# New orders of work on four engines in six fused attention and feed-forward layers

## The diff under test

The orders in `slot` of GpSimd, ScalarE, VectorE and TensorE are replaced. Some steps are cut into two or three so that others can stand between them: the logarithm and the exponential of the norm's guess, the three instructions of the root, maximum and subtraction of the softmax, reciprocal and product of the output, first gate and other gates and factors. An item's work is now laid over two slots in the program instead of three. The floor under the squared norms was a `tensor_scalar` with a constant; now the sums are written beside a constant, which GpSimd sets once, and a reduction takes the maximum of each pair.

```diff
@@ gpsimd
+            nc.gpsimd.memset(sums[:, :, 1], NORM_FLOOR).then_inc(floor_set, 1)
...
             def slot(s):
-                if 1 <= s <= ITEMS:
-                    apply_norms(s - 1, 2)
-                    add_turned(s - 1, 3)
-                    apply_norms(s - 1, 3)
-                    next_rotation(s - 1)
                 if s < ITEMS:
                     add_turned(s, 0)
                     add_turned(s, 1)
                     apply_norms(s, 0)
                     apply_norms(s, 1)
                     add_turned(s, 2)
+                    add_turned(s, 3)
+                    apply_norms(s, 2)
+                    apply_norms(s, 3)
+                    next_rotation(s)
@@ vector
-                nc.vector.tensor_reduce(nrm[:, 0, pair(p)],
+                nc.vector.tensor_reduce(sums[:, pair(p), 0],
                                         sq[:, 2 * p:2 * p + 2, :].rearrange("p k (h d) -> p (k h) d", d=HD), AX.X, ALU.add).then_inc(norm_done, 1)
...
-                nc.vector.tensor_scalar(nrm[:, 0, at], nrm[:, 0, at], NORM_FLOOR, None, ALU.max).then_inc(norm_floored, 1)
+                nc.vector.tensor_reduce(nrm[:, 0, at], sums[:, at, :], AX.X, ALU.max).then_inc(norm_floored, 1)
```

More of the change, by code:

```diff
@@ L735, in build_layers @@
         lns = sb("lns", [P, NUN * UH])
+        sums = sb("sums", [P, NUN * UH, 2])
         lnv = sb("lnv", [P, P])
@@ L768, in build_layers @@
         g_ready, h_ready, gelu_ready, hid_ready, y2_ready = sem("gates_ready"), sem("factors_ready"), sem("gelu_ready"), sem("gated"), sem("ffn_ready")
+        floor_set = sem("floor_set")
         xt_ready, last_var, last_guessed, finished, stored = (
@@ L846, in slot @@
                     add_turned(s, 2)
-            for s in range(ITEMS + 2):
+                    add_turned(s, 3)
+                    apply_norms(s, 2)
+                    apply_norms(s, 3)
+                    next_rotation(s)
+            for s in range(ITEMS + 1):
                 slot(s)
@@ L858, in square, with log_norms @@
                 nc.scalar.activation(sq[:, u, :], rawb[:, u % 2, :], ACT.Square).then_inc(squared, 1)
+            count = {}
+            def log_norms(s, p):
+                at = pair(p)
+                act.wait_ge(norm_floored, NG * s + p + 1)
+                count["log", p] = step.then(nc.scalar.activation(lns[:, at], nrm[:, 0, at], ACT.Ln, scale=LN_SCALE))
             def guess_norms(s, p):
                 at = pair(p)
-                act.wait_ge(norm_floored, NG * s + p + 1)
-                step.then_wait(nc.scalar.activation(lns[:, at], nrm[:, 0, at], ACT.Ln, scale=LN_SCALE))
+                step.wait(count["log", p])
                 nc.scalar.activation(nrm[:, 2, at], lns[:, at], ACT.Exp, scale=-0.5, bias=lift[:]).then_inc(norm_guessed, 1)
@@ L875, in guess_deviation, with square_deviation @@
                 nc.scalar.activation(rstd[:], lnv[:], ACT.Exp, scale=-0.5).then_inc(rstd_guessed, 1)
+            def square_deviation(s):
                 act.wait_ge(rstd_guessed, s + 1)
@@ L920, in slot @@
             def slot(s):
[L921 to L961, removed]
@@ L962, in slot @@
-                if 1 <= s <= ITEMS:
-                    probs(s - 1, 0)
                 if s < ITEMS:
                     square(s, 0)
-                if 1 <= s <= ITEMS:
+                if s >= 1:
+                    probs(s - 1, 1)
                     copy_pT(s - 1, 0)
-            for s in range(ITEMS + 2):
+                if s < ITEMS:
+                    square(s, 1)
+                if s >= 1:
+                    copy_pT(s - 1, 1)
+                if s < ITEMS:
+                    log_norms(s, 0)
+                    guess_norms(s, 0)
+                    square(s, 2)
@@ new lines, in slot @@
+                if s >= 1:
+                    copy_oT(s - 1, 0)
+                if s < ITEMS:
+                    square(s, 3)
+                if s >= 1:
+                    copy_oT(s - 1, 1)
+                if s < ITEMS:
+                    log_norms(s, 1)
+                if s >= 1:
+                    square_deviations(s - 1)
+                if s < ITEMS:
+                    guess_norms(s, 1)
+                    copy_qk(s, 0)
+                if s >= 1:
+                    guess_deviation(s - 1)
@@ new lines, in slot @@
+                if s < ITEMS:
+                    copy_qk(s, 1)
+                if s >= 1:
+                    square_deviation(s - 1)
+                if s < ITEMS:
+                    copy_values(s, 0)
+                if s >= 1:
+                    load_gelu(s - 1)
+                    gelu(s - 1, 0)
+                    gelu(s - 1, 1)
+                if s < ITEMS:
+                    copy_qk(s, 2)
+                if s >= 1:
+                    gelu(s - 1, 2)
+                if s < ITEMS:
+                    copy_values(s, 1)
+                    copy_qk(s, 3)
@@ L970, in _ @@
+                if s >= 1:
+                    load_exp(s - 1)
+                if s < ITEMS:
+                    probs(s, 0)
+            for s in range(ITEMS + 1):
                 slot(s)
@@ L979, in _ @@
             step = Steps(dve, v_step)
+            dve.wait_ge(floor_set, 1)
             def rotate(s, u):
@@ L1001, in floor_norms, with root_square @@
                 dve.wait_ge(norm_done, NG * s + p + 1)
-                nc.vector.tensor_scalar(nrm[:, 0, at], nrm[:, 0, at], NORM_FLOOR, None, ALU.max).then_inc(norm_floored, 1)
-            def roots(s, p):
+                nc.vector.tensor_reduce(nrm[:, 0, at], sums[:, at, :], AX.X, ALU.max).then_inc(norm_floored, 1)
+            count = {}
+            def root_square(s, p):
                 v, t, y = (nrm[:, i, pair(p)] for i in range(3))
                 dve.wait_ge(norm_guessed, NG * s + p + 1)
-                step.then_wait(nc.vector.tensor_tensor(t, v, y, ALU.mult))
-                step.then_wait(nc.vector.scalar_tensor_tensor(t, t, -0.5, y, ALU.mult, ALU.mult))
+                count["square", p] = step.then(nc.vector.tensor_tensor(t, v, y, ALU.mult))
@@ L1010, in roots, with root_error, root, maxima @@
+            def root_error(s, p):
+                v, t, y = (nrm[:, i, pair(p)] for i in range(3))
+                step.wait(count["square", p])
+                count["error", p] = step.then(nc.vector.scalar_tensor_tensor(t, t, -0.5, y, ALU.mult, ALU.mult))
+            def root(s, p):
+                v, t, y = (nrm[:, i, pair(p)] for i in range(3))
+                step.wait(count["error", p])
                 nc.vector.scalar_tensor_tensor(y, t, 1.5, y, ALU.add, ALU.mult).then_inc(root_ready, 1)
+            def maxima(s, G):
+                need(dve, pt_ready, NG * (s - 1) + G + 1)
+                dve.wait_ge(s_ready, NG * s + G + 1)
+                count["maxima", G] = step.then(nc.vector.tensor_reduce(mx[:, G, :], scb[G].rearrange("p (g k) -> p g k", k=KW), AX.X, ALU.max))
@@ L1012, in center, with invert_sums @@
             def center(s, G):
-                dve.wait_ge(s_ready, NG * s + G + 1)
-                need(dve, pt_ready, NG * (s - 1) + G + 1)
+                step.wait(count["maxima", G])
                 s3 = scb[G].rearrange("p (g k) -> p g k", k=KW)
-                step.then_wait(nc.vector.tensor_reduce(mx[:, G, :], s3, AX.X, ALU.max))
                 nc.vector.tensor_tensor(pr[:, G, :].rearrange("p (g k) -> p g k", k=KW), s3,
                                         mx[:, G, :].unsqueeze(2).to_broadcast([P, UH, KW]), ALU.subtract).then_inc(centered, 1)
+            def invert_sums(s, G):
+                dve.wait_ge(o_ready, NG * s + G + 1)
+                ov = attn[:, 2 * G:2 * G + 2, 0:4 * VW].rearrange("p b (h v) -> p b h v", v=VW)
+                need(dve, ot_ready, NG * (s - 1) + G + 1)
+                count["inverse", G] = step.then(nc.vector.reciprocal(rden[:, G, :, :].unsqueeze(3), ov[:, :, :, HD:VW]))
@@ L1020, in take_o @@
             def take_o(s, G):
-                dve.wait_ge(o_ready, NG * s + G + 1)
-                need(dve, ot_ready, NG * (s - 1) + G + 1)
+                step.wait(count["inverse", G])
                 ov = attn[:, 2 * G:2 * G + 2, 0:4 * VW].rearrange("p b (h v) -> p b h v", v=VW)
-                step.then_wait(nc.vector.reciprocal(rden[:, G, :, :].unsqueeze(3), ov[:, :, :, HD:VW]))
                 nc.vector.tensor_tensor(O[:, UH * G:UH * G + UH, :].rearrange("p (b h) d -> p b h d", b=2), ov[:, :, :, 0:HD],
@@ L1035, in add_attention, with scale_deviations @@
                 nc.vector.tensor_tensor(Xm[HI, i, late(h)], X[HI, i, late(h)], y_ps[HI, :], ALU.add).then_inc(xm_ready, 1)
-            def norm_x(s):
+            def scale_deviations(s):
                 i = s // 2 % 2
@@ L1042, in norm_x @@
                 step.then(nc.vector.scalar_tensor_tensor(dev_ps, dev_ps, fpar[:, i, 0:1], rstd[:], ALU.mult, ALU.mult))
+            def norm_x(s):
+                i = s // 2 % 2
                 dve.wait_ge(rstd_squared, s + 1)
@@ L1065, in slot @@
             def slot(s):
```

(107 more changed lines are left out.)

## What the kernel has to compute

```python
def l2norm(t):
    return t / jnp.maximum(jnp.linalg.norm(t, axis=-1, keepdims=True), 1e-12)

def attn_layer(x, Wqkv, qs, ksc, Wo):        # 16 heads of 64, windows of 32
    q, k, v = jnp.split(x @ Wqkv, 3, -1)
    ...
    q = l2norm(q) * qs
    k = l2norm(k) * ksc
    q = q * cos * scale + rotate_half(q) * sin * scale
    k = k * cos * inv + rotate_half(k) * sin * inv
    out = local_attention(q, k, v)           # mask, softmax over 64 keys
    return out.transpose(0, 2, 1, 3).reshape(b, n, INNER) @ Wo

def ffn_layer(x, g, bln, W1, b1, W2, b2):
    xn = (x - mu) / jnp.sqrt(var + 1e-05) * g + bln
    a, gate = jnp.split(xn @ W1 + b1, 2, -1)
    return a * jax.nn.gelu(gate, approximate=False) @ W2 + b2

for i in range(DEPTH):                       # 6 layers, width 128, 256 tokens
    x = attn_layer(shift_tokens(x), ...) + x
    x = ffn_layer(shift_tokens(x), ...) + x
```

## The kernel as it stood

| | before |
|---|---|
| median of 3 runs | 332.24 us (331.6 to 333.18) |
| profiled execution, its own time | 334.58 us |
| span of its slowest core | 332.8 us |
| TensorE busy | 290.1 us (87%) |
| VectorE busy | 234.9 us (71%) |
| ScalarE busy | 208.3 us (63%) |
| GpSimd busy | 135.6 us (41%) |

### Its profile

How to read it: one execution, slowest core, us unless ns; L and a number is a source line. 1 busy time by engine, 2 the same in 40 slices (tenths; PEclk the granted TensorE clock), 3 DMA queues, 4 the chain that set the end, 5 groups by cost and what they waited for, 6 DMA issues and landing times.

```text
span 332.8 us, 10803 instructions; the slowest of 8 cores (326.4 to 332.8 us)
## 1 busy us (share of the span) xinstructions
PE 290.1 (87%) x4409; PEld 202.1 (61%) x4409; DVE 234.9 (71%) x552; ACT 208.3 (63%) x434; POOL 135.6 (41%) x182
## 2 busy tenths in 40 slices
PE   7899887887999989999899999999988999997862
PEld 2565453334776767657576676776756767675752
DVE  2664994593978869688696977869786696885223
ACT  4546794244586684957748677585864858667250
POOL 4720000075653637437454472636725355262000
PEclk9658998999999999999999999999999999999765
DMA  5799000001013063220812209050170201002000
GB/s 105 168 302 291 17 2 0 2 0 50 4 45 119 1 177 106 79 85 2 235 47 79 86 1 274 8 160 5 41 241 2 66 2 35 20 2 65 4 0 16
DMA packets 14671, 24.50 MB, mean 74 GB/s; under 512 B 2739, under 2 KB 6750, under 8 KB 14622
## 3 DMA queue, kind: packets, MB, share of 16 engines
q1 hardware_dynamic: 13968, 23.58, 24.7%
q10 hardware_dynamic: 654, 0.22, 0.3%
HBM read 18.08 MB, written 0.13 MB: 55 GB/s over the span
## 4 chain that ended last, share of the span: by engine, by line
PE 30%; issue 17%; ACT 16%; DVE 11%; POOL 7%; ACTq 0%; POOLq 0%; DVEq 0%
PE tb L1188 5%; PE rawb L1118 5%; DVE nrm L995 4%; ACT L883 3%; PE attn L1132 3%; PE attn L1177 3%; PE tb L1209 3%; PE tb L1217 3%; PE attn L1148 2%; DVE O L1026 2%; POOL part L820 2%; POOL part L821 2%; POOL part L827 2%; ACT V L897 2%; ACT sq L858 2%
## 5 line engine op out<-in xcount | busy, mean ns | idle before, releaser
L820 POOL TENSOR_TENSOR part<-cs 128x256 f32<-128x256 f32 x48 | 34.8, 726 | 125.5 <-DVE cs L990 125.5
L990 DVE TENSOR_TENSOR cs<-rawb,rots 128x1024 f32<-128x1024 f32 x48 | 58.6, 1221 | 6.9 <-ACT sq L858 6.5
L827 POOL TENSOR_TENSOR part<-part,nrm 128x512 f32<-128x512 f32 x48 | 49.5, 1042 | 33.4 <-DVE nrm L1010 31.6
L1118 PE MATMUL rawb<-w,X 128*128 128x512 f32 x96 | 50.4, 608 | 1.8 <-PEq L109 1.1
L858 ACT ACTIVATE sq<-rawb 128x512 f32<-128x512 f32 x48 | 28.5, 593 | 14.3 <-PE rawb L1118 14.3
L821 POOL TENSOR_TENSOR part<-cs 128x256 f32<-128x256 f32 x48 | 34.8, 726 | 0.0
L995 DVE TENSOR_REDUCE nrm<-sq 128x16 f32<-128x1024 f32 x24 | 29.1, 1214 | 3.7 <-ACT sq L858 3.7
L1132 PE MATMUL attn<-idf,part 128*128 128x128 f32 x192 | 27.8, 277 | 2.0 <-POOL part L827 2.0
L1148 PEld LDWEIGHTS attn<-kT,qT 64*32 64x32 f32 x1536 | 22.5, 107 | 11.3 <-ACT kT L891 9.2
L1169 PEld LDWEIGHTS attn<-Vs,pT 64*32 64x32 f32 x768 | 23.8, 110 | 8.6 <-ACT pT L906 8.3
L911 ACT ACTIVATE OT<-attn 128x512 f32<-128x512 f32 x24 | 14.3, 595 | 23.5 <-PE attn L1177 23.5
(11 more groups left out here) (208 smaller groups left out, 598.7 us busy)
## 6 DMA issues: line engine op xcount, KB each, us to landing
w<-w_qkv_dram SPq DMA_DIRECT2D x36, 256.0 KB, 4.4
Vs<-V SPq DMA_DIRECT2D x12, 390.0 KB, 3.6
w<-w_dram SPq DMA_DIRECT2D x18, 192.0 KB, 4.1
wo<-w_o_dram SPq DMA_DIRECT2D x12, 256.0 KB, 5.2
Vs<-V SPq DMA_DIRECT2D x6, 130.0 KB, 4.3
g_wqk_in<-g_qk_dram SPq DMA_DIRECT2D x2, 256.0 KB, 5.2
qks<-qk_scale_dram SPq DMA_DIRECT2D x1, 384.0 KB, 5.2
rotb<-rot_dram SPq DMA_DIRECT2D x1, 256.0 KB, 3.5
```

Source lines behind the costliest of these rows:

```text
L820: nc.gpsimd.tensor_tensor(dst[:, :, 0, :], c[:, :, 0, :], t[:, :, 1, :], ALU.add)
L827: nc.gpsimd.tensor_tensor(p3, p3, nrm[:, 2, UH * u:UH * u + UH].unsqueeze(2).to_broadcast([P, UH, HD]), ALU.mult).then_inc(scaled, 1)
L990: nc.vector.tensor_tensor(dst, src, tab, ALU.mult).then_inc(turned, 1)
L1118: mm(rawb[:, u % 2, :], X[:, l % 2, at(s % 2)], w[:, l % 2, UW * UNITS[u]:UW * UNITS[u] + UW], start=True, stop=True).then_inc(raw_ready, 1)
```

## Expected

TensorE was taken to bound the layers (185.6 of 200 us); waits worth 12.5 us, cut by a third to about 8, then to about 7 us, gave 325.5 us, 8 times in 10 between 319 and 333 us.

## On the chip

New time over old: 0.9854, so faster.

The changed kernel takes 327.92 us (327.8 to 330.11, 4 runs) against 332.41 us of the kernel before (331.6 to 333.18, 4 runs). The ratio is 0.9854 with a 95% interval of 0.9817 to 0.989: 4.5 us faster.

What follows compares the result with a forecast made beforehand.

Steps and rivals of the forecast that it cites:

- The sum for an ordinary slot: TensorE's three waits touched by the reordering: 2.6 + 5.3 + 4.6 = 12.5 us back in 200 us, before deductions.
- The wait for the exponential: TensorE's transposes of the probabilities wait for ScalarE's second exponential; moving it ahead of a copy wins half of 5.3 us.
- The wait for O: TensorE's transposes of O wait for VectorE; the third projection, put before them, covers the division and wins all 5.3 us.
- The wait for the first GELU: TensorE's factors wait for it; one gate goes ahead and other work fills the time, winning all 4.6 us.
- The third off for new waits: Norms' roots come later on VectorE and GpSimd, TensorE meets xn earlier: a third off, leaving about 8 us in 200 us.
- likewise over all twelve items: The gain of about 8 us in 200 us was taken to hold over all twelve items, less at the ends.
- waits that come back: A wait removed often returns at the next one, so the gain was lowered from about 8 to about 7 us.
- The warned-of danger: Second weighing follows its transposes at once, reciprocals lead VectorE's queue: 0.8 us waited per slot would make about 335 us.

## Review

### Why the prediction was right in its direction, and too large in its size

The prediction was 325.5 us, 6.9 us faster; measured were 327.9, 4.5 us faster.

**The main cause.** The new orders close TensorE's gaps in the layers. An undisturbed slot fell from 20.17 to 19.42 us, the same on every core, and the replaced floor has no part in it: with the floor alone the kernel took 332.1 us, the ratio 0.9985 [0.995, 1.0019]. Over the eleven intervals between items the 0.75 us would be 8.3 us, and the first item, which was 1.7 us shorter, comes on top. Only 4.5 of these 10 us arrived. Some 4 us were taken back in slots with a late transfer or without instructions; the rest lies between the median core and the slowest one, and between executions.

**The sum for an ordinary slot came out, in part by luck.** It took three waits, 1.25 us per slot by half of one and the whole of two, and a third off for new waits, 0.83 us. The slot gained 0.75. But by the parts put back one at a time the three terms are worth 0.18, 0.95 and 0.20 us, where the sum, ahead of the third taken off, had 0.26, 0.53 and 0.46: one was nearly twice as large, one less than half.

- *The wait for the exponential*: half of it was expected back; all of it went (0.40 us in the slot's timeline). With the exponential put back behind the copy, the wait returned at 0.40 us but the slot grew by only 0.18, as later waits took up the rest.
- *The wait for O, to be covered by the third projection*: right, and worth more than was said, though 1.6 of its 5.3 us were not a wait for O: in the ninth slot O was there at 249.30, and TensorE went on at 250.94, 1.5 us after a packet of instructions had landed. With that projection put back alone the kernel took 334.8 us, 0.95 us per slot more, because VectorE then stands 0.86 us at a reciprocal that its new order has put ahead of the second rotation.
- *The wait for the first GELU, to be covered by splitting the gates*: it went, but the reason was the wrong one. With the gates in one piece again TensorE stood only 0.07 us ahead of the factors and the kernel took 329.7 us. ScalarE's order, which moved a copy of V behind the GELUs, is the likely reason; it was not run by itself.
- *The third off for new waits*: at least one came, 0.2 us per slot for the gated values, where there had been none.

**The step that failed** is that the ordinary slot holds "likewise over all twelve items", with only 1 us taken off for waits that come back. By the 0.75 us of the eleven intervals and the 1.7 us of the first item 10 us would have been won; 4.5 were. What took the rest back can't be seen in the rows of an ordinary slot:

- *The shifted copy of V.* Its copy on ScalarE moved later and the weighing moved earlier, from 4.27 to 2.92 us after the slot's first projection. A transfer that had time to spare now held the weighing back by up to 1.5 us. Between the first xn and the eighth, intervals 1 to 7 took 138.4 us where seven slots of 19.42 make 135.9; with 0.35 us that one of them had too long before as well, 2.1 us are lost. With V copied earlier the weighing started at 2.92 us in all of them.
- *TensorE without instructions.* In the eighth interval it stood 3.3 us, and then ran for 5 us at a mean clock of 0.72. This stop was there before too (23.8 us instead of 20.17, median), so it isn't the change's doing, but in the profiled executions it grew from 3.6 to 4.7 us over the slot and swallowed what that slot should have given. When the last layer's weights were sent 9.7 us later, and nothing else was changed, the interval fell from 24.1 us (median of the cores) to 19.4, at most 19.8 on any core, and the kernel to 321.6 us. On every core TensorE went on 1.2 to 1.6 us after a packet of 16 KB of instructions had landed, with the change and without it. So the stop is one for want of instructions, and its length comes from the weights that fill the DMA engines just when the next packet is due. The delay was not tried on the kernel before. The Trainium skill says in "Runtime: NRT & Kernel Launch", section "Instruction fetch mechanics", that instructions are refilled in blocks of 16 KiB, the next one while the current one runs, and that the cost is mostly hidden. The trace agrees on the size for one of its two instruction queues: 35 packets for 0.57 MB. It was not hidden here: 3.3 us, and the measurement decides.

  Another stop of this kind stands near the end, 0.9 to 1.8 us on seven cores, without any weights in transfer; on three of them the last interval was about 21 us instead of about 19. In the medians of the cores the last three intervals gave 1.5 us instead of 2.25.

Against the median cores of the two profiled executions the books are: first item 1.7 us won, intervals 1 to 7 3.1 us, interval 8 minus 0.3, intervals 9 to 11 1.5 us, together 6.0 us. The time, which is that of the slowest core, gained 4.5. Part of the difference is that the profiled execution before was a long one: its median core took 330.2 us, while in 25 other executions of that kernel the median core took 327.0 to 329.1. The interval that varies most from one core to the next is the eighth (21.1 to 24.5 us in that execution), and with the floor alone its median was 21.7 us. So the stop may usually be shorter in the kernel before than the books say, and the change may have lengthened it by more than 1.1 us; no trace here shows that.

**The warned-of danger** was that the weighing would wait for the copy of the transposed probabilities, and that VectorE's queue would be held by the reciprocals. In the undisturbed slot TensorE stood for neither (two waits for that copy, 1.6 us together, in 200 us); the place was right, but what held the weighing back in most slots was a transfer. The danger in VectorE's queue is real: with the third projection put back, and the weighing late by it, the kernel took 334.8 us.

What is not settled is how the gain divides among the four orders. The undone parts cost 0.95, 0.20 and 0.18 us per slot, more together than the 0.75 won, since they depend on one another. Nor is it shown why the stop's length differed between cores (3.6 us above the slot in the median, 1.0 to 4.3 us, in the kernel before), nor what sets the moment at which a packet is asked for.

### What to carry to other kernels

When an order is tightened, look up every transfer whose start or whose use it moves: one that never appears among the waits may have only a few us to spare, and here 3 us of slack lost turned it into a wait. Then compare all repetitions of a loop and not one of them: here the ordinary one said 8.3 us, the first item 1.7 more, and 4.5 arrived. Where a profile shows an idle TensorE with nothing that released it, or put down to an engine that was long done, look when the last packet of instructions landed. A long transfer that isn't needed soon should not be sent just where that packet is due: delaying one batch of weights gave 6.4 us here, more than four reordered engines.

### What the runs showed of the hardware

TensorE can stand for want of instructions in straight code. Instructions come in packets, 35 of 16 KB and 14 of 8 KB, on the DMA engines that also carry the weights; the weighing of a slot runs 128 short matmuls, each with a weight load, in some 2 us, and a packet late among weights cost 3.3 us, and a lower clock after it. The stops ended 1.2 to 1.6 us after a packet of 16 KB had landed, on all eight cores of both kernels. Without any weights in transfer such stops still took up to 1.8 us.

VectorE was held up by GpSimd where its instruction read two operands from SBUF. The norms' roots in the kernel after, by the timeline, with GpSimd's adds beside them:

```profile
166.33 0.72 POOL L824 TENSOR_TENSOR part<-cs 128x256 f32<-128x256 f32 x1
166.44 0.65 DVE L1028 SCALAR_TENSOR_TENSOR nrm<-nrm 128x16 f32<-128x16 f32 x1
167.01 0.72 POOL L825 TENSOR_TENSOR part<-cs 128x256 f32<-128x256 f32 x1
...
167.33 0.43 DVE L1033 SCALAR_TENSOR_TENSOR nrm<-nrm 128x16 f32<-128x16 f32 x1
```

In the kernel before, with GpSimd idle, the same two instructions took 0.17 us each, and so they did in the kernel after from 241.41 us, between two instructions of GpSimd. Here each ends within 0.04 us of the end of the GpSimd instruction beside it, 167.09 and 167.05, 167.76 and 167.73. The Trainium skill, "SBUF — State Buffer", section "Who interferes with whom", says that a VectorE instruction with two SBUF inputs contends with a GpSimd instruction that reads SBUF, and that the shared ports are an exclusive lock; the trace agrees, as each of the two waited out the GpSimd instruction beside it. From 110 to 310 us the two took 411 and 285 ns on average against 175 and 175 before; with two pairs of norms to a slot that is some 0.7 us of VectorE per slot, off the path that sets the slot's length as far as the gaps of TensorE show; no run tried it.
